# Expert tiles of two 64-row halves for the rows with attention

## The chip, the cores and the metric

The kernel runs on one core of one Trainium2 chip. The metric is device time in microseconds (us), the median over runs; the kernel before has 582.58 us (three runs, 581.49 to 583.02).

## The reference, cut to what matters

An input of 4 sequences of 1024 tokens, 128 wide, goes through a layer norm, a recurrent attention and a residual, and then through a second layer norm, a mixture of experts and a second residual. Only every third of the last positions gets an attention output (`out3[:, -N:]` of a stack of two zeros and the output); all other tokens keep `x`. The mixture is:

```
logits = x @ w_router.T
_, top_idx = jax.lax.top_k(logits, TOP_K)          # TOP_K = 1 of E = 16
scores = jax.nn.sigmoid(logits) * mask
masked_inputs = scores.T[:, :, None] * x[None, :, :]
gate_up = jnp.einsum('eth,ehf->etf', masked_inputs, gate_up_proj)   # 128 -> 2 x 256
gate, up = jnp.split(gate_up, 2, axis=-1)
expert_out = jnp.einsum('etf,efh->eth', up * jax.nn.silu(gate), down_proj)  # 256 -> 128
shared = jax.nn.silu(x @ w_gate.T) * (x @ w_up.T) @ w_down.T
```

All data are 32-bit floats. Each token goes through one expert of 16, and through the shared part.

## The kernel before, in words

The tokens are held in two sets. OTHERS are the rows without attention, two thirds of all; their routing and experts lie beside the recurrence. MIXED are the 1368 rows with attention; they can be routed only after the attention is done, so they come last in the program, from about 482 us on.

For a set, the rows are sorted by expert with a scatter in DRAM into tiles of 128 rows, each of which has one expert. Since an expert's rows seldom fill its last tile, the number of tiles is fixed for the worst case, (1368 - 16) // 128 + 16 = 26 for MIXED; slots without a token hold a row whose token number is out of bounds, and are dropped when the results are scattered. The tiles are worked on in pairs (U = 2), so MIXED takes 13 pairs, as RUNS[2]. The program of each engine is written out by hand; semaphores alone order the engines. For pair k the steps are:

- SyncE (SP) loads the pair's rows from `slot_rows` (4 buffers deep, `load_rows`), and between the loads sends the finished rows of OTHERS to the output (`store_others`, 20 of them).
- TensorE (PE) transposes the two tiles (`x_transposes`, line 2241), ScalarE (ACT) copies them out of PSUM (line 1055); PE multiplies each tile with its expert's gate and up weights (`gate_up`, line 2247, 512 columns wide: one matrix product is two records in the trace). The expert's number is read into a PE register from the table `te` (line 2232, TENSOR_LOAD), and the weights `gu` and `dw` of all 16 experts lie in SBUF; the register sets where in them the product reads.
- ACT applies the silu to the gate half (line 1061); VectorE (DVE) multiplies by the up half (`gate`, line 1582).
- PE transposes the product in four parts (`h_transposes`, line 2254), ACT copies it (line 1065), PE multiplies with the down weights (`down`, line 2264, four products of 128 columns).
- DVE adds the residual (`add_base`, line 1906); GpSimd (POOL) scatters the two tiles to the output rows (line 1410).

The loop is shifted: in pair k PE does, in this order, `gate_up` of tile 0 of pair k+1, `h_transposes` of pair k, `gate_up` of tile 1 of pair k+1, `x_transposes` of pair k+2, `down` of pair k. In PSUM a tile's gate and up result fills one bank on all 128 partitions.

One other place of the kernel uses a part of PE's columns: `output` (line 2341) reads the attention out with stationary operands 32 columns wide, whose results go to four different groups of 32 partitions, in turn.

Of the kernel before, what the change touches and what calls it, by code (L numbers as in the profile page):

```python
# [9 lines left out]
ALU = mybir.AluOpType  # L10
# [8 lines left out]
P = 128  # L19
# [14 lines left out]

U = 2


class Tokens:


    def __init__(self, name, rows, valid):
        self.name, self.rows = name, rows
        self.n = len(rows)

        self.need = (valid - E) // P + E
        self.tiles = -(-self.need // U) * U
        self.groups = [(4 * g, min(4 * g + 4, self.n)) for g in range(-(-self.n // 4))]
# [8 lines left out]

OTHERS = Tokens("others", [j for j in range(ROWS) if j % 3], 2 * B * (N // 3))
MIXED = Tokens("mixed", [j for j in range(ROWS) if j % 3 == 0], B * NOUT)

# [13 lines left out]
def constants():  # L73

    p = np.arange(P)
    parts = {}
    parts["ident"] = np.eye(P)
    parts["block"] = (p[:, None] // HD == p[None, :] // HD)
    parts["minus"] = -1.0 * parts["block"]
    parts["heads"] = (p[:, None] // HD == np.arange(H)[None, :])  # L80
    parts["diag8"] = (p[:, None] % HD == np.arange(HD)[None, :])
    parts["pair"] = np.concatenate([np.zeros((P, H)), parts["heads"], np.zeros((P, H))], 1)
    parts["before"] = (p[:, None] < p[None, :])
    parts["ones"] = np.ones((P, P))
# [11 lines left out]
    parts["tile_rows"] = np.tile(P * np.arange(OTHERS.tiles)[None, :], (P, 1))  # L96
# [125 lines left out]
def build(nc, a, out, xs, ys, scr):  # L222

    ctx = ExitStack()
    with ctx:
# [133 lines left out]
        for t in (MIXED, OTHERS):  # L359
# [22 lines left out]
            if t is MIXED:  # L382
                q["r_te"], q["r_tf"] = take(t.tiles * E), take(t.tiles)
            else:
# [16 lines left out]

            q["te"] = sb("te_" + t.name, [1, t.tiles // U * 4], I32)


# [14 lines left out]
        def xT_shared(t, g):  # L419
# [13 lines left out]
        e_row = steps[:].rearrange("p a b c -> p (a b c)")[:, L1 * 5 * P:L1 * 5 * P + DEEP * U * (2 * D + 1)  # L433
                                                           ].rearrange("p (b u d) -> p b u d", b=DEEP, u=U)
        e_to = sb("e_to", [P, MIXED.tiles // U, U], I32)
        e_y = sb("e_y", [P, 2, U, P])
# [25 lines left out]
        def b_out_of(b):  # L462
# [21 lines left out]
        s_gat, s_fin, s_out = two("s_gathered"), sem("s_final"), sem("s_out")  # L484
        s_to, s_sent = sem("s_e_tokens"), two("s_e_sent")
        s_rv, s_rg = sem("s_route_vector"), sem("s_route_gpsimd")
        s_row = [sem(f"s_e_rows{b}") for b in range(DEEP)]
# [10 lines left out]
                Run(OTHERS, BESIDE, both - BESIDE, BESIDE, ((BESIDE + 1) // 2, BESIDE // 2)),  # L498
                Run(MIXED, 0, MIXED.tiles // U, both, ((BESIDE + 1) // 2 + both - BESIDE, BESIDE // 2))]
        block = ctx.enter_context(nc.Block())  # L500

# [91 lines left out]
        def _(sp):  # L593
# [161 lines left out]

            stores = [(b, part) for b in range(B) for part in range(5)]
            for k in range(DEEP):
                load_rows(k)
            for k in range(2, run.n):
# [4 lines left out]
                if k >= 3:  # L764
                    for b, part in stores[2 * k - 6:2 * k - 4]:
                        store_others(b, part)
# [648 lines left out]
        def _(dve):  # L1415
# [40 lines left out]

            def tile_bases(q):

                en = lambda ap: ap.rearrange("p (e n) -> p e n", e=E)
                link(V.tensor_scalar(q["r_ni"], q["r_sum"], float(P - 1), None, ALU.add))  # L1460
                link(V.tensor_scalar(q["r_ni"], q["r_ni"], 7, 7, ALU.logical_shift_right, ALU.logical_shift_left))
                link(V.tensor_copy(q["r_nt"], q["r_ni"]))
# [3 lines left out]
            def route_part(part):  # L1466
# [21 lines left out]
                if part == 8:  # L1488
                    dve.wait_ge(*taken("totals", 0))
                    link(V.tensor_reduce(q["r_sum"], en(q["r_tot"])[:, :, 1:], AX.X, ALU.add))  # L1490
                    tile_bases(q)
                    settle()
# [18 lines left out]
            def route(t):  # L1511
# [27 lines left out]
                settle()  # L1539
                tile_bases(q)  # L1540
                settle()
# [11 lines left out]
                te = q["r_te"][0:1].rearrange("p (m e) -> p m e", e=E)  # L1553
                link(V.tensor_tensor(te, q["r_ti"][0:1].unsqueeze(1).to_broadcast([1, t.tiles, E]),
                                     c["tile_rows"][0:1, 0:t.tiles].unsqueeze(2).to_broadcast([1, t.tiles, E]), ALU.is_le))
                link(V.tensor_reduce(q["r_tf"][0:1], te, AX.X, ALU.add))
                V.tensor_scalar(q["te"][:].rearrange("p (m u) -> p m u", u=4)[:, :, 0:U],
                                q["r_tf"][0:1].rearrange("p (m u) -> p m u", u=U), float(E - 1), None, ALU.min
                                ).then_inc(s_te, 1)
# [321 lines left out]

            route(MIXED)
            for g in range(1, len(MIXED.groups)):
                for k in (0, 1):
# [35 lines left out]
        def _(pe):  # L1920
# [323 lines left out]
            def gate_up(run, i, k, b, u):  # L2244
                ex = pe.snap(then[u], min_val=0, max_val=E - 1)
                pe.wait_ge(s_ex, i + (k + run.g0 + 1))
                T.matmul(b_gu(run, b)[u], e_xT[:, b, u], gu[:, bass.ds(ex * (2 * F), 2 * F)],  # L2247
                         start=True, stop=True).then_inc(s_eg, 1)
# [9 lines left out]
            def down(run, i, k, of):  # L2258
                ex = [pe.snap(r, min_val=0, max_val=E - 1) for r in of]
                pe.wait_ge(s_eo, i + (k + run.g0 + (0 if run is RUNS[2] and (type(i) is not int or i + k) else 1)))  # L2260
                pe.wait_ge(s_ehc, i + (k + run.g0 + 1))
                for u in range(U):
# [173 lines left out]
```

## Time and profile before

| | |
|---|---|
| timed, median of 3 runs | 582.58 us (581.49 to 583.02) |
| profiled execution, first to last instruction (span) | 578.3 us |
| TensorE clock granted, mean over the span | 0.991 |
| busy: PE / DVE / ACT / POOL | 513.8 / 465.3 / 275.4 / 391.1 us |
| stretch of the MIXED pairs on PE | about 517 to 569 us |
| last scatter issued on POOL | 571.7 us |

The profiled execution's own time is its span; the timed median is 4.3 us above that, which is launch and end around the first and last instruction. Busy time is the sum of an engine's records, and matrix products overlap in them. In the last stretch PE's records stand almost without gaps, while the other engines wait part of the time.

### The profile page before, as it was taken

Reading aid. Unit: us, or ns where it says so; the run is one execution under the profiler, and the core shown is the slowest. Engines: PE = TensorE matmul, PEld = TensorE weight load, DVE = VectorE, ACT = ScalarE, POOL = GpSimd, SP = SyncE. Lnnn points to the kernel's source line nnn. Section 1 sums busy time; section 2 is a strip of 40 time slices with the busy share of each in tenths; the row PEclk is TensorE's granted clock in tenths of the full one; section 3 lists DMA queues with packets and bytes.
Section 4 is the critical chain, followed back from the end, with each engine's and each line's share of the span. In section 5 each row is a group of like instructions: output and inputs, shape, how many; then the busy total and the mean of one; then the engine's idle time right before and its main releaser. Section 6 shows DMA issues by size and latency. Waiting matters only on the chain.

```text
span 578.3 us, 7106 instructions
## 1 busy us (share of the span) xinstructions
PE 513.8 (89%) x1883; PEld 272.4 (47%) x1883; DVE 465.3 (80%) x782; ACT 275.4 (48%) x579; POOL 391.1 (68%) x401
## 2 busy tenths in 40 slices
PE   3799999999999999889888898989999999789992
PEld 2544434445554534344355555544554346446552
DVE  4889999998999999999788898589999888524331
ACT  3657655455554645333254266554554435614341
POOL 3288788978787878875697433347767767576554
PEclk9999999999999999999899999999999999999997
DMA  6910125930000378000261123311100001143440
GB/s 173 213 48 18 37 66 143 302 97 1 1 0 1 96 237 284 0 1 1 61 168 38 47 57 93 97 36 29 36 28 10 10 1 47 64 151 104 109 115 0
DMA packets 42411, 43.65 MB, mean 75 GB/s; under 512 B 4776, under 2 KB 35622, under 8 KB 41992
## 3 DMA queue, kind: packets, MB, share of 16 engines
q1 hardware_dynamic: 38212, 36.66, 23.6%
q0 software_dynamic: 3120, 6.09, 3.7%
q10 hardware_dynamic: 1040, 0.43, 0.3%
q8 instruction: 17, 0.28, 0.2%
q14 instruction: 22, 0.18, 0.1%
HBM read 24.79 MB, written 19.37 MB: 76 GB/s over the span
## 4 chain that ended last, share of the span: by engine, by line
PE 60%; DVE 18%; issue 8%; POOL 6%; ACT 5%; DMA 2%; POOLq 0%; SPq 0%; DVEq 0%; ACTq 0%
PE ps L2247 9%; DVE grown L1696 6%; PE ps L2196 6%; PE ps L2264 5%; PE ps L2206 5%; PE ps L2197 5%; POOL grown L1293 4%; DVE ps L1730 3%; PE ps L2305 3%; PE ps L1952 3%; PE ps L2308 3%; PE ps L2306 3%; PE ps L2178 2%; PE ps L2254 2%; PE ps L2164 2%
## 5 line engine op out<-in xcount | busy, mean ns | idle before, releaser
L1696 DVE TENSOR_TENSOR grown<-ps,steps 128x1536 f32<-128x1536 f32 x64 | 112.2, 1752 | 1.7
L1293 POOL TENSOR_TENSOR grown<-grown 128x512 f32<-128x512 f32 x64 | 80.6, 1268 | 41.7 <-DVE grown L1718 41.1
L2196 PE MATMUL ps<-grown,cst 128*128 128x512 f32 x128 | 69.4, 624 | 11.9 <-DVE grown L1696 11.5
L2247 PE MATMUL ps<-steps 128*128 x128 | 65.8, 610 | 5.6 <-issue 4.9
L1038 ACT ACTIVATE uv<-ps 128x512 f32<-128x512 f32 x64 | 38.1, 597 | 65.5 <-DVE grown L1718 64.1
L1172 POOL TENSOR_TENSOR uv<-uv,steps 128x512 f32<-128x512 f32 x64 | 67.5, 1075 | 0.0
L2197 PE MATMUL ps<-grown,cst 128*128 128x512 f32 x128 | 66.1, 598 | 0.0
L2206 PE MATMUL ps<-uv,cst 128*128 128x512 f32 x128 | 60.4, 594 | 0.1
L1381 POOL TENSOR_TENSOR early<-state,qT 128x512 f32<-128x512 f32 x22 | 37.7, 1712 | 32.2 <-DVE state L1710 32.2
L1582 DVE TENSOR_TENSOR e_h<-rk,ps 128x256 f32<-128x256 f32 x64 | 25.3, 418 | 36.9 <-PE ps L2254 20.1
L1718 DVE TENSOR_TENSOR grown<-ps,steps 128x512 f32<-128x512 f32 x64 | 43.5, 680 | 5.6 <-PE ps L2196 5.0
L1724 DVE TENSOR_TENSOR ps<-ps,steps 128x512 f32<-128x512 f32 x64 | 44.2, 691 | 1.8 <-PE ps L2197 1.7
L1730 DVE TENSOR_TENSOR ps<-ps,grown 128x512 f32<-128x512 f32 x60 | 41.6, 693 | 4.2 <-POOL grown L1293 3.1
L1061 ACT ACTIVATE rk<-ps 128x256 f32<-128x256 f32 x64 | 23.9, 384 | 39.6 <-PE ps L2247 38.7
L2196 PEld LDWEIGHTS ps<-grown,cst 128*128 128x128 f32 x128 | 21.7, 191 | 43.2 <-DVE grown L1696 30.8
L1410 POOL DMA_INDIRECT out<-e_y,e_to x26 | 25.8, 991 | 21.8 <-DVE e_y L1906 17.5
L2197 PEld LDWEIGHTS ps<-grown,cst 128*128 128x128 f32 x128 | 24.6, 192 | 31.2 <-issue 31.2
L2264 PE MATMUL ps<-steps,e_hT 128*128 x256 | 35.9, 283 | 3.4 <-ACT e_hT L1065 3.4
L2206 PEld LDWEIGHTS ps<-uv,cst 128*128 128x128 f32 x128 | 24.2, 190 | 30.9 <-issue 29.8
L1358 POOL COPY early<-early 128x32 f32<-128x32 f32 x63 | 20.8, 338 | 24.9 <-DVE early L1801 24.5
L2264 PEld LDWEIGHTS ps<-steps,e_hT 128*128 128x128 f32 x256 | 31.5, 191 | 9.9 <-issue 8.9
L1110 ACT ACTIVATE uv<-steps,cst 128x128 f32<-128x128 f32 x88 | 30.6, 511 | 8.4 <-PE ps L2308 8.4
(258 smaller groups left out, 1045.8 us busy)
## 6 DMA issues: line engine op xcount, KB each, us to landing
steps<-gate_up_proj SPq DMA_DIRECT2D x1, 4096.0 KB, 15.6
slot_rows<-no_row SPq DMA_DIRECT2D x1, 3469.5 KB, 15.8
steps<-slot_rows SPq DMA_DIRECT2D x13, 257.0 KB, 3.0
xs_others<-zeros SPq DMA_DIRECT2D x1, 2496.0 KB, 10.9
steps<-xs_others SPq DMA_DIRECT2D x19, 128.0 KB, 2.2
ys_others<-e_y SPq DMA_DIRECT2D x19, 128.0 KB, 1.8
early<-chain_m SPq DMA_DIRECT2D x4, 512.0 KB, 6.3
xf<-x SPq DMA_DIRECT2D x4, 495.0 KB
```

What stands on the lines that cost most here:

```text
L1038: S.activation(ucopy[:, h], bank[2 * h + 1], ACT.Copy).then_inc(s_uc[h], 1)
L1172: return G.tensor_tensor(wide(dst, w), wide(src, w), per_col(tile, k, 1, h, w), ALU.mult)
L1293: G.tensor_tensor(decayed[:, h], decayed[:, h], work[:, h, 1], ALU.add).then_inc(s_add[h], 1)
L1696: V.tensor_tensor(grown[:, :, h].rearrange("p e (x w) -> p e x w", w=HD), st, per_col(tile, FF, 3, h, HD), ALU.mult).then_inc(s_prod[h], 1)
L1718: V.tensor_tensor(wide(work[:, h, 1], HD), wide(ps[h][:, 1], HD), per_col(tile_of(i), PP, 1, h, HD), ALU.mult).then_inc(s_uterm[h], 1)
L1724: V.tensor_tensor(wide(bank[2 * h], HD), wide(bank[2 * h], HD), per_col(tile_of(i), K, 1, h, HD), ALU.mult).then_inc(s_term[h], 1)
L1730: V.tensor_tensor(dst, bank[2 * h], decayed[:, h], ALU.add).then_inc(s_state[h], 1)
L2196: T.matmul(bank[2 * h + 1], c["block"], work[:, h, 1], start=True, stop=True).then_inc(s_usum[h], 1)
L2197: T.matmul(bank[2 * h], c["minus"], work[:, h, 0], start=True, stop=True).then_inc(s_red[h], 1)
L2206: T.matmul(bank[4 + h], c["ident"], vterm[:, h], start=i in (0, L1), stop=i + 1 in (L1, NT)).then_inc(s_ba[h], 1)
L2247: T.matmul(b_gu(run, b)[u], e_xT[:, b, u], gu[:, bass.ds(ex * (2 * F), 2 * F)], start=True, stop=True).then_inc(s_eg, 1)
L2264: ins = T.matmul(b_y(run, k % 2)[:, u * D:(u + 1) * D], e_hT[:, u, f * P:(f + 1) * P], dw[:, bass.ds(ex[u] * F + f * D, D)], start=(f == 0 ...
```

## The change

MIXED's tiles get two halves of 64 rows (`SUB`), each with an expert of its own (`subs_of = 2`). The worst case is then (1368 - 16) // 64 + 16 = 37 halves, rounded up to 40, in 20 tiles or 10 pairs. OTHERS keep tiles of one expert. Each `gate_up` product becomes two, one for the lower 64 rows into PSUM partitions 0 to 63 and one for the upper into 64 to 127; each still streams 512 columns of weights. `down` becomes eight products of 128 columns in place of four. The lower half reads its expert's weights where they lie, by register, as before. The upper half's weights are copied by DVE to a fixed place (`w_gu_mixed`, `w_dw_mixed`, two buffers each), and the upper product reads them there after a wait on `s_upper`. DVE reads the experts' numbers into registers of its own for this. The routing rounds each expert's rows to 64 instead of 128, and the table of experts covers 40 halves. SP sends three stores of OTHERS after each load instead of two.

```diff
-MIXED = Tokens("mixed", [j for j in range(ROWS) if j % 3 == 0], B * NOUT)
+MIXED = Tokens("mixed", [j for j in range(ROWS) if j % 3 == 0], B * NOUT, 2)
...
+        def upper_copied(run, k, down):
+
+            if not down:
+                return max(2 * k, 1)
+            return min(2 * k + 3, 2 * run.n)
...
+            def upper_gate_up(k):
+
+                if k >= 2:
+                    dve.wait_ge(s_eg, (k - 1 + RUNS[2].g0) * U)
+                for u, ex in enumerate(upper_experts(dve, RUNS[2], k, expert)):
+                    ins = V.tensor_copy(w_gu_mixed[:, k % 2, u], gu[:, bass.ds(ex * (2 * F), 2 * F)])
+                ins.then_inc(s_upper, 1)
+
+            def upper_down(k):
+
+                if k >= 2:
+                    dve.wait_ge(s_ey, k - 1 + RUNS[2].g0)
+                for u, ex in enumerate(upper_experts(dve, RUNS[2], k, expert)):
+                    ins = V.tensor_copy(w_dw_mixed[:, k % 2, u], dw[:, bass.ds(ex * F, F)])
+                ins.then_inc(s_upper, 1)
...
+            upper_gate_up(0)
+            upper_gate_up(1)
+            upper_down(0)
             dve.wait_ge(s_gat[0], 16 * AHEAD)
...
             def pair(i, k, ahead):
+                if ahead > 1:
+                    upper_gate_up(k + 2)
                 if ahead:
                     gate(RUNS[2], i, k + 1, (k + 1) % 2)
+                if ahead:
+                    upper_down(k + 1)
                 add_base(i, k)
...
+                T.matmul(b_gu(run, b)[u][0:SUB], e_xT[:, b, u, 0:SUB], gu[:, bass.ds(ex * (2 * F), 2 * F)],
+                         start=True, stop=True)
+                if not u:
+                    pe.wait_ge(s_upper, upper_copied(run, i + k, False))
+                T.matmul(b_gu(run, b)[u][SUB:], e_xT[:, b, u, SUB:], w_gu_mixed[:, (i + k) % 2, u],
                          start=True, stop=True).then_inc(s_eg, 1)
...
+                pe.wait_ge(s_upper, upper_copied(run, i + k, True))
                 for u in range(U):
+                    y = b_y(run, k % 2)[:, u * D:(u + 1) * D]
                     for f in (0, 1):
-                        ins = T.matmul(b_y(run, k % 2)[:, u * D:(u + 1) * D], e_hT[:, u, f * P:(f + 1) * P],
-                                       dw[:, bass.ds(ex[u] * F + f * D, D)], start=(f == 0), stop=(f == 1))
+                        T.matmul(y[0:SUB], e_hT[:, u, f * P:f * P + SUB], dw[:, bass.ds(ex[u] * F + f * D, D)],
+                                 start=(f == 0), stop=(f == 1))
+                        ins = T.matmul(y[SUB:], e_hT[:, u, f * P + SUB:(f + 1) * P],
+                                       w_dw_mixed[:, (i + k) % 2, u, f * D:(f + 1) * D], start=(f == 0), stop=(f == 1))
```

On PE, one of the middle MIXED pairs stood in the program like this before (ISA rows set registers; TENSOR_LOAD reads the experts' numbers; sizes are partitions x columns of the result):

```order
L2232 TENSOR_LOAD te_mixed
L2247 ISA
L2247 MATMUL ps<-steps 128x512
L2254 MATMUL ps<-cst,e_h 128x128 x4
L2247 ISA
L2247 MATMUL ps<-steps 128x512
L2241 MATMUL ps<-cst,steps 128x128 x2
L2259 ISA
L2264 ISA
L2264 MATMUL ps<-steps,e_hT 128x128
```

In the changed program the same pair begins so (lines 2302 and 2306 are the lower and upper gate and up products, 2332 and 2334 the lower and upper down products):

```order
L2283 TENSOR_LOAD te_mixed
L2302 ISA
L2302 MATMUL ps<-steps 64x512
L2306 MATMUL ps<-steps 64x512
L2313 MATMUL ps<-cst,e_h 128x128 x4
L2302 ISA
L2302 MATMUL ps<-steps 64x512
L2306 MATMUL ps<-steps 64x512
L2292 MATMUL ps<-cst,steps 128x128 x2
L2318 ISA
L2332 ISA
L2332 MATMUL ps<-steps,e_hT 64x128
```

Each product of 128 rows has become two of 64 rows that stand next to each other; the transposes between them still use all 128 columns.

On DVE, two middle pairs held only these rows before:

```order
L1582 TENSOR_TENSOR e_h<-rk,ps 128x256 x2
L1906 TENSOR_TENSOR e_y<-ps,steps 128x256
L1582 TENSOR_TENSOR e_h<-rk,ps 128x256 x2
L1906 TENSOR_TENSOR e_y<-ps,steps 128x256
```

One pair of the changed program (line 1607 is `gate`, 1953 `add_base`):

```order
L521 TENSOR_LOAD te_mixed
L522 ISA
L1916 COPY steps<-steps 128x512
L1916 ISA
L1916 COPY steps<-steps 128x512
L1607 TENSOR_TENSOR e_h<-rk,ps 128x256 x2
L521 TENSOR_LOAD te_mixed
L522 ISA
L1924 COPY steps<-steps 128x256
L1924 ISA
L1924 COPY steps<-steps 128x256
L1953 TENSOR_TENSOR e_y<-ps,steps 128x256
```

Two loads of expert numbers and four copies have come in around the same three instructions; the copies for the gate and up products serve the pair after the next, those for the down products the next pair.

## Rows read from the trace of the kernel before

**Rows 1.** The page's first line.
```profile
span 578.3 us, 7106 instructions
```

**Rows 2.** Chain that ended last, MIXED pairs: start us, length us, engine, tile, line.
```profile
523.93 1.12 PE ps L2247 x2
525.05 0.44 PE ps L2254 x4
525.49 0.86 PE ps L2247 x2
526.35 0.22 PE ps L2241 x2
526.57 0.97 PE ps L2264 x8
527.53 0.17 issue
...
542.91 0.81 issue
...
562.91 1.12 PE ps L2247 x2
```

**Rows 3.** Busy us of a stretch: PE, PEld, DVE, ACT, POOL (records), clock, DMA.
```profile
523.93:562.91 38.98, 36.17 (x180) 23.23 (x181) 13.87 (x32) 16.39 (x40) 21.86 (x30) 1.00 0.46 116
```

**Rows 4.** The same chain at its end.
```profile
566.55 0.43 DVE e_y L1906
...
567.83 0.98 POOL out L1410
```

**Rows 5.** Timeline of PE around the products of 32 columns: start us, length us.
```profile
454.00 3.79 PE L2341 MATMUL ps<-early,cst 128*32 128x512 f32 x16
457.71 1.13 PE L2305 MATMUL ps<-grown,cst 128*128 128x512 f32 x2
458.68 1.02 PE L2306 MATMUL ps<-grown,cst 128*128 128x512 f32 x2
...
462.11 1.02 PE L2308 MATMUL ps<-uv,cst 128*128 128x512 f32 x2
463.06 3.78 PE L2341 MATMUL ps<-early,cst 128*32 128x512 f32 x16
...
476.25 2.91 PE L2341 MATMUL ps<-early,cst 128*32 128x256 f32 x32
479.09 0.51 PE L2358 MATMUL ps<-wout_router,wnat 128*128 128x144 f32 x2
```

**Rows 6.** Timeline of weight loads in the first of these stretches.
```profile
454.88 0.15 PEld L2341 LDWEIGHTS ps<-early,cst 128*32 128x32 f32 x4 [0.73 <-issue]
455.78 0.15 PEld L2341 LDWEIGHTS ps<-early,cst 128*32 128x32 f32 x4 [0.75 <-issue]
```

**Rows 7.** Line 2232: ns min/median/max of one, first and last start.
```profile
L2232 PEldq TENSOR_LOAD <-te_mixed x13: 532/537/1112, 508.8 to 562.1; - x13
```

**Rows 8.** DVE's groups by form: busy us, mean ns of one | idle before.
```profile
L1582 DVE TENSOR_TENSOR e_h<-rk,ps 128x256 f32<-128x256 f32 x64 | 25.3, 418 | 36.9 <-PE ps L2254 20.1 <-ACT rk L1061 15.2 <-issue 1.6
L1906 DVE TENSOR_TENSOR e_y<-ps,steps 128x256 f32<-128x256 f32 x13 | 5.5, 425 | 6.4 <-PE ps L2264 6.4
L1658 DVE COPY ps<-cst 128x512 f32<-128x512 f32 x2 | 1.3, 690 | 0.2 <-ACT steps L828 0.2
L1804 DVE COPY early<-early 128x128 f32<-128x128 f32 x1 | 0.3, 268 | 0.0
```

**Rows 9.** Timeline of DVE and POOL ahead of the MIXED pairs.
```profile
498.26 0.69 DVE L1567 TENSOR_TENSOR uv<-grown,ps 128x512 f32<-128x512 f32 x1 [0.36 <-ACT grown L992]
...
511.54 0.97 POOL L1187 DMA_INDIRECT slot_rows<-early,slots_mixed  x1 [0.30 <-issue]
...
514.14 2.09 DVE L1889 TENSOR_TENSOR xf<-xf,early 128x1280 f32<-128x1280 f32 x2 [5.42 <-DMA slot_rows<-early,slots_mixed]
```

**Rows 10.** Groups of POOL from 517 to 567 us.
```profile
L1410 POOL DMA_INDIRECT out<-e_y,e_to x22 | 21.8, 992 | 19.2 <-DVE e_y L1906 15.9 <-issue 3.4
```

More of the change, by code:

```diff
@@ L35, with __init__ @@
 U = 2
+SUB = P // 2
 class Tokens:
-    def __init__(self, name, rows, valid):
+    def __init__(self, name, rows, valid, subs_of):
         self.name, self.rows = name, rows
         self.n = len(rows)
-        self.need = (valid - E) // P + E
-        self.tiles = -(-self.need // U) * U
+        self.subs_of = subs_of
+        self.need = (valid - E) // (P // subs_of) + E
+        self.tiles = -(-self.need // (subs_of * U)) * U
+        self.subs = subs_of * self.tiles
         self.groups = [(4 * g, min(4 * g + 4, self.n)) for g in range(-(-self.n // 4))]
@@ L54, in __init__ @@
         self.t, self.first, self.n, self.g0, self.base = t, first, n, g0, base
-OTHERS = Tokens("others", [j for j in range(ROWS) if j % 3], 2 * B * (N // 3))
-MIXED = Tokens("mixed", [j for j in range(ROWS) if j % 3 == 0], B * NOUT)
+OTHERS = Tokens("others", [j for j in range(ROWS) if j % 3], 2 * B * (N // 3), 1)
+MIXED = Tokens("mixed", [j for j in range(ROWS) if j % 3 == 0], B * NOUT, 2)
 def row_valid():
@@ L382, in build @@
             if t is MIXED:
-                q["r_te"], q["r_tf"] = take(t.tiles * E), take(t.tiles)
+                q["r_te"], q["r_tf"] = take(t.subs * E), take(t.subs)
             else:
@@ L485, in build @@
         s_to, s_sent = sem("s_e_tokens"), two("s_e_sent")
+        s_upper = sem("s_upper_weights")
         s_rv, s_rg = sem("s_route_vector"), sem("s_route_gpsimd")
@@ L499, in build, with upper_experts @@
                 Run(MIXED, 0, MIXED.tiles // U, both, ((BESIDE + 1) // 2 + both - BESIDE, BESIDE // 2))]
+        def upper_copied(run, k, down):
+            if not down:
+                return max(2 * k, 1)
+            return min(2 * k + 3, 2 * run.n)
+        def upper_experts(engine, run, k, regs):
+            engine.load(regs, fb[run.t.name]["te"][0:1, (k + run.first) * 4 + U:(k + run.first) * 4 + 2 * U])
+            return [engine.snap(r, min_val=0, max_val=E - 1) for r in regs]
         block = ctx.enter_context(nc.Block())
@@ L756, in _ @@
             stores = [(b, part) for b in range(B) for part in range(5)]
+            assert 3 * (run.n - 3) >= len(stores)
             for k in range(DEEP):
@@ L764, in _ @@
                 if k >= 3:
-                    for b, part in stores[2 * k - 6:2 * k - 4]:
+                    for b, part in stores[3 * k - 9:3 * k - 6]:
                         store_others(b, part)
@@ L1882, in _ @@
             route(MIXED)
+            expert = [dve.alloc_register(f"upper{u}") for u in range(U)]
+            dve.wait_ge(s_te, 1)
+            def upper_gate_up(k):
[10 more added lines that the diff above has]
+                ins.then_inc(s_upper, 1)
             for g in range(1, len(MIXED.groups)):
@@ L2246, in gate_up @@
                 pe.wait_ge(s_ex, i + (k + run.g0 + 1))
[L2247 removed]
+                if run.t is OTHERS:
+                    T.matmul(b_gu(run, b)[u], e_xT[:, b, u], gu[:, bass.ds(ex * (2 * F), 2 * F)],
+                             start=True, stop=True).then_inc(s_eg, 1)
+                    return
+                T.matmul(b_gu(run, b)[u][0:SUB], e_xT[:, b, u, 0:SUB], gu[:, bass.ds(ex * (2 * F), 2 * F)],
[3 more added lines that the diff above has]
+                T.matmul(b_gu(run, b)[u][SUB:], e_xT[:, b, u, SUB:], w_gu_mixed[:, (i + k) % 2, u],
                          start=True, stop=True).then_inc(s_eg, 1)
@@ L2261, in down @@
                 pe.wait_ge(s_ehc, i + (k + run.g0 + 1))
+                if run.t is OTHERS:
+                    for u in range(U):
+                        for f in (0, 1):
+                            ins = T.matmul(b_y(run, k % 2)[:, u * D:(u + 1) * D], e_hT[:, u, f * P:(f + 1) * P],
+                                           dw[:, bass.ds(ex[u] * F + f * D, D)], start=(f == 0), stop=(f == 1))
+                    ins.then_inc(s_ey, 1)
+                    return
+                pe.wait_ge(s_upper, upper_copied(run, i + k, True))
                 for u in range(U):
+                    y = b_y(run, k % 2)[:, u * D:(u + 1) * D]
                     for f in (0, 1):
-                        ins = T.matmul(b_y(run, k % 2)[:, u * D:(u + 1) * D], e_hT[:, u, f * P:(f + 1) * P],
-                                       dw[:, bass.ds(ex[u] * F + f * D, D)], start=(f == 0), stop=(f == 1))
+                        T.matmul(y[0:SUB], e_hT[:, u, f * P:f * P + SUB], dw[:, bass.ds(ex[u] * F + f * D, D)],
+                                 start=(f == 0), stop=(f == 1))
+                        ins = T.matmul(y[SUB:], e_hT[:, u, f * P + SUB:(f + 1) * P],
+                                       w_dw_mixed[:, (i + k) % 2, u, f * D:(f + 1) * D], start=(f == 0), stop=(f == 1))
                 ins.then_inc(s_ey, 1)
```

27 lines of the change are left out of this document (17 added, 10 removed).

## Prediction

> **What bounds the kernel now.** I read the page first for the span, 578.3 us [rows 1], then followed the chain of work that ended last into the stretch that the change touches. There it is PE, one piece behind the other: the gate and up products of tile 0 (1.12 us with the stall ahead of their weights), four transposes (0.44), the products of tile 1 (0.86), two transposes (0.22), the down products (0.97), and a short "issue" gap before the next pair, 0.17 us in one pair and 0.81 in the worst [rows 2]. So a pair costs what PE needs for it. Pair 1 starts at 523.93 and pair 11 at 562.91 [rows 2]: ten pairs in 38.98 us, 3.90 each. In that stretch DVE is busy for 13.87 us and POOL for 21.86 [rows 3], so both have room. At the very end the chain leaves PE through `add_base` to POOL's last four scatters [rows 4]; that tail is the same for the last two pairs of any number of pairs, and I leave it as it is.
>
> The sum is made on the span of the profiled execution; the timed median is 4.3 us above it, and I take that difference as unchanged. So a saving is subtracted from 582.58.
>
> **What the change removes.** Three pairs of thirteen. Every pair but the last holds the products of the pair that follows, so twelve full pairs become nine: 3 x 3.90 = 11.7 us.
>
> **What it adds to each pair that stays.** Let P be the new length of a full pair. Then the saving is 11.7 - 9 x (P - 3.90), less what the start costs.
>
> *The two halves of a product.* A gate and up product was two records of 512 columns, 0.86 us [rows 2]; it becomes four, two for each half. No row shows 64 columns. Both ends: if the halves run beside each other it stays near 0.86; if one behind the other, it is 1.72. The nearest row is `output`, whose products have 32 columns of the stationary operand and go to four different partition groups in turn. Sixteen records of 512 columns took from 454.00 to 457.71, 3.71 us [rows 5]; one behind the other, at 0.43 each, they would take 6.9. The weight loads show how: they come in fours, 454.88 and 455.78 [rows 6], so four records pass in 0.90. Four records are what one changed product has, so I take 0.90 in place of 0.86. For the down products, 32 records of 256 and 128 columns (16 each, 6144 columns in all) took from 476.25 to 479.09 [rows 5], 0.46 ns per column; 16 records of 128 columns are then 0.94, against 0.97 now. The halves of `down` thus cost nothing, if they do run side by side; the price of losing that is in the third rival.
>
> *Changing between part and whole of the array.* The transposes still use 128 columns, so PE changes over four times a pair (after tile 0's products, before tile 1's, after them, before `down`). The rows show both directions: into the narrow form, 462.11 to 463.06 is 0.95 where a product takes 0.86, so 0.09; out of it, four rounds of 0.90 end 0.11 before 457.71, and the product that follows takes 0.97 to 458.68 instead of 0.86 [rows 5], so 0.22. Two of each are 0.62.
>
> *The gap at the pair's start.* Now 3.90 less the five pieces at their plain length (0.86 + 0.44 + 0.86 + 0.22 + 0.97 = 3.35) leaves 0.55 a pair for the gap and the weights loaded behind it. Part of it is PE's read of the expert numbers, 0.54 us and up to 1.11 [rows 7]. In the changed pair `down` starts later after its operand is ready, since tile 1's products and two changes stand before it, so PE's sequencer can read ahead under it. The bounds are 0 and 0.55; I take the middle, 0.28.
>
> P = 2 x 0.90 + 0.44 + 0.22 + 0.94 + 0.62 + 0.28 = 4.30, with 4.02 and 4.57 as ends. The loss is 9 x 0.40 = 3.6.
>
> *DVE.* Each pair gains two reads of expert numbers and four copies. A 128x512 copy is bounded by the copy of 128x128 within SBUF, 0.27, and the 128x512 copy into PSUM, 0.69; a 128x256 copy by 0.27 and the 0.43 of other 128x256 work [rows 8]. With two `gate` (0.42) and one `add_base` (0.43) [rows 8] and two reads at 0.54 [rows 7] a pair is 2 x 0.69 + 2 x 0.43 + 0.84 + 0.43 + 1.07 = 4.58 at the upper end and 1.08 + 0.84 + 0.43 + 1.07 = 3.42 at the lower. PE's 4.30 lies between, nearer the upper, but the reads can run under the instruction before them (0.43 twice), which leaves 3.7 even with slow copies. So I price the copies at nothing: the cover is PE's pair. Behind the copies stand `gate` (PE's next four transposes wait for it) and `add_base` (POOL's scatter waits). PE's own wait on the copies, with all of PE queued behind it, is for copies made one pair earlier, so it passes.
>
> *The start.* Six copies and three reads lie ahead of 514.14, where DVE now idles 5.42 us [rows 9]; at the upper prices they take 4 x 0.69 + 2 x 0.43 + 3 x 0.54 = 5.2. They fit. But POOL's last scatters, which end at 512.51 [rows 9] and are on the chain, now run beside DVE's copies; no row shows what that does. From below nothing; from above the length of the three copies that fall on two scatters, 2.0. Most rows of POOL beside DVE show scatters near 0.98 [rows 4, 10], so I take 0.4; the first products' change into the narrow form adds 0.1. The larger expert table (640 entries for 416) is followed by DVE's wait of 0.36 for ACT [rows 9] and costs nothing. The shorter fill of empty slots and SP's three stores per load (20 stores as before) are off the chain, covered by loads that run four buffers ahead.
>
> The sum: 11.7 - 3.6 - 0.5 = 7.6 us saved, so 575.0. With P at 4.02 and no hold of POOL it is 10.5 (572.1); with P at 4.57 and 2.1 at the start 3.6 (579.0).
>
> **Rivals.**
> *DVE or POOL sets the pace.* If the reads on DVE do not overlap and copies are slow, its pair is 4.6, and some 0.3 of waits for silu between them make 4.9: 11.7 - 9.0 - 0.5 = 2.2 saved, 580.4. The same could come from POOL: per pair it is busy 2.19 [rows 3] with 0.31 of issue gaps (3.4 over 11 [rows 10]); if each scatter had to stand still for DVE's copies (2.24 at most), 4.7, and 578.7 to 581. For it speaks that DVE's upper sum exceeds PE's; against it that these bounds add up the worst of all prices.
> The Trainium skill, SBUF — State Buffer, section "SBUF: two separate sides", says why POOL could stand still: DVE and GpSimd share a port pair under an exclusive lock, a copy of 32-bit data within SBUF takes it, and GpSimd cannot write the descriptors of its transfers meanwhile. That rule speaks against this change in particular, as it puts exactly such copies beside scatters; no run here shows it yet.
>
> *The halves run one behind the other.* Then each gate and up product costs 1.72 and `down` 1.94, P is 2 x 1.72 + 0.66 + 1.94 + 0.62 + 0.28 = 6.94, and the change loses 9 x 3.04 + 2.2 - 11.7 = 17.9: about 600. It decides from P = 3.90 + 11.2 / 9 = 5.14 on. For it: a register now gives the lower half's address, which no narrow product of this kernel has. Against it: the rounds of four records in `output`, unless their gain came from having four groups and two give none.
>
> *The changes over cost more than shown* (0.9 in place of 0.62, say, with the full gap): P = 4.9, no more than 2 us saved, within the measurement. A change within 0.3% (1.7 us) of no change is about what a measurement of this kernel can't tell.
>
> **How the numbers follow.** PE paces as summed, 572.1 to 579.0: 0.58. DVE or POOL paces, or the changes cost more, 578.7 to 583: 0.22, of which 0.10 lies within 0.3% of before. Halves one behind the other, or a slower pace beyond 5.14: 0.15. Better than 572: 0.05. The predicted time is the first case's 575.0. The range from 571.5 to 583.0 leaves out the serial case and little else. Faster by over 0.3%: 0.75; within 0.3%: 0.10; slower by over 0.3%: 0.15.
>
> **What would show it.** In the changed kernel's trace: starts of pairs 4.3 apart, 4.0 to 4.6; four records of a gate and up product passing in 0.9; changes of 0.1 and 0.2 around the transposes; no long wait of PE for DVE's copies; copies between 0.27 and 0.69; scatters on POOL still near 1.0. It is wrong if line 2306's records start 0.86 after line 2302's, if PE waits on `s_upper` or `gate` in each pair, or if scatters grow by a copy's length.

## The result, and the profile of the changed kernel

The changed kernel takes 572.06 us (median, 571.16 to 572.62) against 582.67 for the kernel before in the same session: a ratio of 0.9824, 95% interval 0.9806 to 0.9841, which is 10.3 us saved, 9.3 to 11.3 (the two medians by themselves lie 10.6 apart). The prediction was 7.6 saved, 575.0, with 572.1 to 579.0 for the case that TensorE paces as summed; the measured time stands at the fast edge of that case. The direction and the engine that sets the pace were right; most of the prices were too high.

The page's first line, which answers to [rows 1]:
```profile
span 570.7 us, 7245 instructions
```
Span against span gives 7.6 us, the predicted number to the digit, and the timed runs give 10.3. That agreement is an accident of two single executions; the second group of experiments shows where it comes from. It also sets right a number from ahead of the prediction: the 4.3 us between the span of the kernel before and its timed median were put down to launch and end, and taken as unchanged. Every run lists its time and its span, and they differ by 1.8 (572.5 and 570.7 in this profile). The other 2.5 mean that the profiled execution was a faster one than the timed ones; in the changed kernel the whole difference is 1.4.

The chain that ended last, in the MIXED pairs (start us, length us, engine, tile, line), answers to [rows 2]. L2302 and L2306 are the lower and the upper half of a gate and up product, L2313 and L2292 the transposes, L2332 the lower half of `down`:
```profile
526.92 0.54 PE ps L2302
...
527.89 0.59 PE ps L2313 x4
528.48 0.57 PE ps L2302
...
529.06 0.42 PE ps L2302
...
529.49 0.37 PE ps L2292 x2
529.86 0.25 PE ps L2332
...
530.12 0.10 PE ps L2332
...
530.88 0.48 PE ps L2302
...
550.83 0.29 issue
...
555.19 0.61 PE ps L2302
```
Pair 1 starts at 526.92, pair 8 at 555.19: 28.27 / 7 = 4.04 us a pair, against 3.90. The "issue" piece that stood in every pair of before is there twice, 0.10 (at 542.79) and 0.29. Each piece behind a change between narrow and whole array is 0.15 longer than its plain length: 0.59 for four transposes of 0.44, 0.57 for a product of 0.42, 0.37 for 0.22, 0.25 for 0.10. That is about the length of a weight load: behind such a change the load starts with the product that needs it (at 528.41, 0.13 long), while within one form the next load starts under the product ahead of it (in the kernel before at 535.58, under the product that starts at 535.47).

The timeline of TensorE at the start of pair 1 (start us, length us) shows the halves side by side:
```profile
526.81 0.64 PE L2302 MATMUL ps<-steps 128*64 x1
526.82 0.64 PE L2306 MATMUL ps<-steps 128*64 128x512 f32 x1
...
527.29 0.59 PE L2302 MATMUL ps<-steps 128*64 x1
527.30 0.59 PE L2306 MATMUL ps<-steps 128*64 128x512 f32 x1
```
The upper record starts 0.01 behind the lower one, and the next two 0.48 later. Groups of DVE and POOL (busy us, mean ns of one | idle before), against [rows 8, 10]:
```profile
L1916 DVE COPY steps<-steps 128x512 f32 x20 | 7.6, 423 | 2.4 <-issue 1.9
L1924 DVE COPY steps<-steps 128x256 f32 x20 | 5.4, 309 | 3.9 <-issue 2.2 <-PE ps L2334 1.7
...
L1435 POOL DMA_INDIRECT out<-e_y,e_to x20 | 20.3, 1017 | 18.6 <-DVE e_y L1953 15.6 <-issue 3.0
L1417 POOL CAST e_to<-steps 128x2 int32<-128x2 f32 x10 | 3.0, 313 | 0.0
```
Busy time of the stretch from pair 1 to pair 8 (PE, PEld, DVE, ACT, POOL, clock, DMA), against [rows 3]:
```profile
526.92:555.19 28.27, 27.89 (x212) 13.03 (x212) 17.85 (x51) 12.10 (x28) 16.20 (x21) 1.00 0.50 127
```
DVE is busy for 17.85 / 7 = 2.55 us a pair, POOL for 2.3: neither sets the pace.

### The profile page after: what moved, and what is told of

Same layout as the page of the kernel before. It is cut to its first block, busy times and chain, and to the rows that moved or that the text cites. A ratio compares the mean times of both kernels' runs of the same rounds, so it can differ in the third digit from the quotient of the medians.

```text
span 570.7 us, 7245 instructions
## 1 busy us (share of the span) xinstructions
PE 507.8 (89%) x1949; PEld 262.5 (46%) x1949; DVE 473.2 (83%) x813; ACT 271.2 (48%) x567; POOL 386.3 (68%) x392
## 4 chain that ended last, share of the span: by engine, by line
PE 59%; DVE 19%; issue 7%; POOL 6%; ACT 5%; DMA 2%; SPq 0%; POOLq 0%; DVEq 0%; ACTq 0%
DVE grown L1721 6%; PE ps L2299 5%; PE ps L2247 5%; PE ps L2257 5%; PE ps L2248 5%; POOL grown L1318 4%; PE ps L2302 4%; DVE ps L1755 3%; PE ps L2375 3%; PE ps L2003 3%; PE ps L2324 3%; PE ps L2378 3%; PE ps L2376 3%; PE ps L2229 3%; PE ps L2313 2%
## 5 line engine op out<-in xcount | busy, mean ns | idle before, releaser
L2247 PE MATMUL ps<-grown,cst 128*128 128x512 f32 x128 | 68.5, 616 | 12.3 <-DVE grown L1721 11.9
L2248 PE MATMUL ps<-grown,cst 128*128 128x512 f32 x128 | 65.4, 592 | 0.0
L1607 DVE TENSOR_TENSOR e_h<-rk,ps 128x256 f32<-128x256 f32 x58 | 22.7, 416 | 21.9 <-ACT rk L1086 16.3
L2299 PE MATMUL ps<-steps 128*128 x76 | 38.4, 606 | 2.4 <-issue 1.9
L1086 ACT ACTIVATE rk<-ps 128x256 f32<-128x256 f32 x58 | 21.6, 384 | 34.2 <-PE ps L2306 20.6
L1826 DVE TENSOR_REDUCE early<-early 128x32 f32<-128x288 f32 x63 | 28.5, 453 | 6.4 <-POOL early L1383 4.3
L1197 POOL TENSOR_TENSOR grown<-state,steps 128x512 f32<-128x512 f32 x22 | 31.5, 1448 | 2.4 <-DVEq L1835 2.4
L1435 POOL DMA_INDIRECT out<-e_y,e_to x20 | 20.3, 1017 | 18.6 <-DVE e_y L1953 15.6
```

The source lines that it names most:

```text
L1197: return G.tensor_tensor(wide(dst, w), wide(src, w), per_col(tile, k, 1, h, w), ALU.mult)
L2247: T.matmul(bank[2 * h + 1], c["block"], work[:, h, 1], start=True, stop=True).then_inc(s_usum[h], 1)
L2248: T.matmul(bank[2 * h], c["minus"], work[:, h, 0], start=True, stop=True).then_inc(s_red[h], 1)
```

## The experiments

### What the halves cost

**Whole products on 20 tiles.**
```diff
-                if run.t is OTHERS:
+                if True:
                     T.matmul(b_gu(run, b)[u], e_xT[:, b, u], gu[:, bass.ds(ex * (2 * F), 2 * F)],
```
(the same in `down`, and no copies). 

> The 20 tiles of the changed kernel, but each product whole again: all 128 rows of a tile take the lower half's expert (so the upper halves' outputs use the wrong expert's weights), no copies, no change between part and whole of the array. Theory A, the form of the halves costs what the changes between narrow and whole array and the longer products cost, less the gap that vanished: pairs of 3.90 us as before, so 9 x 0.14 = 1.3 us faster than the changed kernel, about 570.8. Theory B, the gap at a pair's start was never TensorE's to give and vanishes with fewer pairs in any form: pairs of about 3.4, 566 to 567. Theory C, VectorE or GpSimd sets the pace at 4.0: the same time as the changed kernel, 572.

Measured: 571.19 us, ratio 0.9808 (0.979 to 0.9825), and pairs of 3.74 to 3.80 where nothing disturbs, 3.93 on average (527.19 to 554.69 over seven). Theory A: the three pairs alone give 11.2 us, and the halves take about 1 of it back. That 1 is an estimate: the intervals of the two runs overlap, and it is the distance of the pairs that speaks for it, 9 x (4.04 - 3.93) = 1.0.

**Halves on 26 tiles.**
```diff
+        if subs_of > 1:
+            self.tiles = 26
         self.subs = subs_of * self.tiles
```


> The changed kernel with the tile count of before, 26 tiles of two halves each, thirteen pairs in place of ten. Theory A, the halves cost 0.14 us in each pair that has the next pair's products and some 0.5 us at the start, and the whole gain comes from the three pairs that are gone: 572.1 + 3 x 4.04 = 584.2, that is 1.6 us slower than before. Theory B, the gain comes from elsewhere too (a start that is shorter, loads or stores placed better): 581 or less. Theory C, the halves cost more over many pairs than over ten: 586 or more.

Measured: 584.53, ratio 1.0043 (1.0027 to 1.0058), 2.5 us slower than before. Pairs 1 to 11 start at 525.36 to 566.08, 4.07 apart; twelve times 0.17 is 2.0. Theory A: the form by itself is a small loss, and the whole gain is in the pairs that are gone.

**Both halves in the same columns.**
```diff
-                T.matmul(b_gu(run, b)[u][SUB:], e_xT[:, b, u, SUB:], w_gu_mixed[:, (i + k) % 2, u],
+                T.matmul(b_gu(run, b)[u][0:SUB], e_xT[:, b, u, SUB:], w_gu_mixed[:, (i + k) % 2, u],
```
(and in `down`, where a tile's two upper products now also follow its two lower ones). 

> The changed kernel with both halves of a product in the same half of the array: the upper rows' products write partitions 0 to 63 as well (so the upper halves' outputs are not computed). Theory A, the halves ran beside each other because they stood in different column groups; in the same one they run one behind the other: 1.7 us for a gate and up product in place of 0.85 and 1.8 for the down products in place of 0.9, a pair 2.6 longer, 6.6, and with some 2 more at the start and the end 572.1 + 9 x 2.6 + 2.6 = 598. Theory B, 64 columns of the array cost half of 128 wherever they stand: pairs near 4.1 and 572 to 573.

Measured: 594.67, ratio 1.0212 (1.0189 to 1.0235). The chain of one pair:
```profile
530.08 0.86 PE ps L2302 x2
530.94 0.86 PE ps L2306 x2
531.80 0.59 PE ps L2313 x4
532.38 1.00 PE ps L2302 x2
533.39 0.86 PE ps L2306 x2
534.24 0.37 PE ps L2292 x2
```
Now 0.86 stands for each half, and pairs are 6.42 apart (their row transposes start at 527.75 to 572.72 over seven). So it is the two column groups that let the halves share the time; 64 columns by themselves cost what 128 do. Theory A, with pairs and time a little below its 6.6 and 598. This is the prediction's rival of halves one behind the other, 6.94 there; the loss is 12 us against the kernel before, and for the gate and up products it was avoided by the place of the output alone.

**No copies.**
```diff
-                T.matmul(b_gu(run, b)[u][SUB:], e_xT[:, b, u, SUB:], w_gu_mixed[:, (i + k) % 2, u],
+                T.matmul(b_gu(run, b)[u][SUB:], e_xT[:, b, u, SUB:], gu[:, 0:2 * F],
...
-            upper_gate_up(0)
-            upper_gate_up(1)
-            upper_down(0)
```


> The changed kernel without VectorE's copies and its reads of the upper halves' experts: the upper half of every product reads the weights of expert 0 where they lie (so the upper halves' outputs use the wrong expert's weights), and TensorE's waits on the copies go. Theory A, TensorE alone sets the pace and the copies lie under it: pairs still start 4.04 us apart and the time stays within 1.5 us of the changed kernel's 572.1. Theory B, the copies cost something, by VectorE's time in each pair or by a hold of GpSimd's work while a copy runs: nine pairs shorter by at least 0.2 us each or pair 1 starting at least 1 us sooner, 570 or less. In either case the casts of GpSimd, 313 ns on average in the changed kernel and 212 before, fall back to about 212 if it is the copies that lengthen them, and stay near 313 if not.

Measured: 571.40, ratio 0.9821 (0.9805 to 0.9837), the ratio of the changed kernel, and pairs of 4.05 (525.69 to 554.04 over seven). GpSimd's casts:
```profile
L1417 POOL CAST e_to<-steps 128x2 int32<-128x2 f32 x10 | 2.0, 211 | 0.0
```
They are back from 313 ns to 211, and the scatters of `out` from 1017 to 994. So the copies do hold GpSimd, by 0.10 a cast and 0.02 a scatter on average, and it costs no time: GpSimd waits 15.6 us for `e_y` in the changed kernel. The scatters that are held are three at whose start a copy was running and had 0.24 to 0.32 us to go: they took 1.09 to 1.23, and the same three without copies 0.98 to 1.03. The rival with GpSimd standing still for whole copies, 4.7 us a pair, is far off. Theory A. The rule that the prediction named from the Trainium skill (SBUF — State Buffer, section "SBUF: two separate sides"), an exclusive lock of the port pair, agrees with the longer casts.

### Where 3 us lay between the profiles and the clocks

**Second profiles of both kernels**, unchanged. 

> The kernel before, unchanged, for a second profile. In its first profile TensorE's granted clock was 1.00 from 488 to 526 us; in that of the changed kernel it was 0.59 from 492 to 496 and 0.50 from 520 to 523. Theory A, such a drop comes to some executions of either kernel, and the first profile of before happened to have none: the second shows a stretch below 1.00 near 492 or near 520 in about half of the cases and then a span of 579.5 to 581. Theory B, the drop belongs to the change: again 1.00 throughout and 578.3.

> The changed kernel, unchanged, for a second profile. Theory A, the drop of the granted clock near 520 comes to some executions and not to others: pair 1 starts at 526.8 with it, as in the first profile, and near 525 without it, and the span is 569 without it. Theory B, the drop belongs to the change: again 0.50 near 520, pair 1 at 526.8, span 570.7. In either case the distance of the pairs is 3.9 to 4.3 us, 4.04 on average.

**Products of zeros in two pauses of TensorE**, in the changed kernel and in that of before.
```diff
+                    if t is MIXED and g == 0:
+                        pe.wait_ge(s_fa, n)
+                        keep_busy(7, 3, HALF)
                     pe.wait_ge(s_fh, 2 * n + 2)
...
-            keep_busy(1, 9, HALF)
+            keep_busy(1, 10, HALF)
+            keep_busy(1, 1, HALF // 2)
```


> The changed kernel with products of zeros, whose results nothing reads, in two pauses of TensorE: three of 512 columns in the 2.8 us ahead of the first down products of the shared expert (493.26), and one and a half more behind the nine ahead of the first row transposes (518.11). Theory A, the drops of the granted clock follow these pauses: 1.00 from 488 to 526 us in the profile, pair 1 no later than 525.0, and 1.5 to 3.3 us faster than the changed kernel's 572.1, 569 to 570.5. Theory B, the drops have another cause: they are seen again, and the time is 572 or, with the added products in the way of the row transposes, 0.3 more.

> The kernel before with the products of zeros in the two pauses of TensorE, as in the run fill (three of 512 columns ahead of the first down products of the shared expert, one and a half more ahead of the first row transposes). Theory A, the drop of the granted clock near 492 comes to most executions of either kernel (9 of the 10 so far, without fill 7 of 8): the kernel before gains 1.3 to 2.5 us as well, 579.5 to 581, and the clock is 1.00 from 488 to 526. Theory B, only the changed kernel loses time to the clock: 582.

(The count "9 of the 10" in this expectation is wrong: it was 7 of the 8 profiles without the fill.) Measured: the second profiles have spans of 579.6 (before) and 569.1 (changed), and pair 1 of the changed kernel starts at 524.53. With the fill the changed kernel takes 569.82, ratio 0.9787 (0.9766 to 0.9808), and the kernel before 580.21, ratio 0.9968 (0.9958 to 0.9977). Two stretches of five profiles; after the busy times of the engines stand the granted clock (third number from the end), DMA share and GB/s. The changed kernel, first profile:
```profile
492.00:496.00 4.00, 2.74 (x13) 2.75 (x14) 2.38 (x7) 3.96 (x9) 1.80 (x2) 0.59 0.18 49
...
520.00:524.00 4.00, 4.00 (x13) 0.94 (x10) 1.15 (x3) 0.79 (x3) 3.12 (x4) 0.57 0.23 64
```
Its second profile:
```profile
492.00:496.00 4.00, 2.91 (x13) 2.91 (x14) 2.25 (x6) 3.95 (x9) 1.63 (x2) 0.57 0.17 49
...
520.00:524.00 4.00, 4.00 (x26) 1.57 (x24) 2.25 (x6) 2.44 (x6) 3.37 (x6) 1.00 0.22 59
```
The kernel before, first profile:
```profile
492.00:496.00 4.00, 2.17 (x17) 2.08 (x18) 2.97 (x10) 3.95 (x10) 2.07 (x3) 1.00 0.20 50
...
520.00:524.00 4.00, 3.77 (x20) 2.28 (x18) 1.90 (x5) 2.02 (x5) 2.54 (x6) 1.00 0.21 55
```
Its second profile:
```profile
492.00:496.00 4.00, 2.40 (x11) 2.41 (x12) 2.69 (x8) 3.95 (x10) 1.90 (x2) 0.71 0.17 49
...
520.00:524.00 4.00, 4.00 (x15) 2.01 (x14) 1.26 (x3) 2.12 (x6) 3.08 (x4) 1.00 0.42 127
```
The changed kernel with the fill:
```profile
492.00:496.00 4.00, 3.75 (x22) 2.44 (x21) 3.01 (x9) 3.95 (x10) 1.90 (x2) 1.00 0.19 49
...
520.00:524.00 4.00, 4.00 (x32) 1.87 (x30) 2.41 (x9) 2.11 (x5) 2.54 (x6) 1.00 0.18 51
```
The clock has two levels, 2.4 and 1.2 GHz, and a mean such as 0.59 is a stretch with both. Without the fill it fell near 492 in 10 of 11 profiles and near 520 in 5 of 11, two of these with whole products; with the fill in none of three. The first profile of before, on which the prediction was made, is the only one without a fall near 492. What a fall costs shows in the products behind the first pause, in the changed kernel:
```profile
493.26 3.42 PE L2229 MATMUL ps<-wT,uv 128*128 128x128 f32 x16 [2.82 <-DVE uv L1592]
```
The same sixteen took 2.05 in the first profile of before. Near 520 the first product of tile 0 and that of the next pair start 5.01 apart (519.43, 524.44) where the clock fell, and 3.32 apart (518.84, 522.16; with the fill 518.00, 521.32) where it didn't. Like with like, the profiles agree with the timed runs: one fall each, 579.6 to 569.1; no fall, 578.0 (before with the fill) to 567.7. That is 10.5 and 10.3. The falls follow the pauses (2.82 us; 1.46 and 0.57 around one short group of transposes) and go when the pauses are filled, so theory A holds in all four runs, and it holds for both kernels: 2.2 us of the changed one (its intervals with and without the fill just overlap), 1.9 of the one before. Near 492 the change has no part in it. Near 520 that isn't shown: the kernel before fell there in neither of its two profiles, and in the one with the early read of the next group. The Trainium skill (TensorE: Matmul & The Clock Gate, section "What's actually happening") says that the clock is gated by how busy the engine has been; by that rule the fill is the remedy, and the rows agree, with a clock of 1.00 in both stretches.

### The gap at a pair's start

**The expert numbers read one pair earlier**, in the kernel before and in the changed one.
```diff
-                        next_experts(run, i, k + 1)
+                        if run.t is MIXED and k:
+                            for u in range(U):
+                                pe.reg_mov(now[u], then[u])
+                                pe.reg_mov(then[u], soon[u])
+                        else:
+                            next_experts(run, i, k + 1)
...
                     if ahead > 1:
+                        if run.t is MIXED:
+                            read_soon(run, k + 2)
                         x_transposes(run, i, k + 2, k % 2, loaded(i, k + 2))
```


> The kernel before with one thing changed in its MIXED pairs: TensorE reads the expert numbers of pair k + 2 into two further registers ahead of the row transposes of pair k, not at the start of pair k + 1. Theory A, the gap at a pair's start (0.34 from the end of the down products to the next product at 535.47) is this read, which begins 0.51 behind the start of the down products and is not over when they end; ahead of them it is hidden, pairs go from 3.90 to about 3.5 and twelve of them save 4 to 5 us: 577 to 578.5. Theory B, the gap belongs to the order of the products or the load of their weights: pairs of 3.9 and 582, as before.

> The same earlier read of the expert numbers in the changed kernel. Theory A, here the read already lies under the down products (it begins 0.12 behind their start and is over before they end, 529.90 to 530.48), so nothing is to be had but the rare pair whose read takes 1.0: 571 to 572.1, pairs of 3.92 but for one. Theory B, the gap is not the read but something else that the halves hide or not: also 572.1, but then the same read in the kernel before gains nothing either. Theory C, the read now holds up the addresses of the down products: pairs of 4.1 or more and 573 to 574.

Measured: the kernel before falls to 576.03, ratio 0.989 (0.9869 to 0.9911), 6.4 us; the changed one to 570.64, ratio 0.9798 (0.9778 to 0.9818), some 1.5 us below it without the early read, with intervals that overlap. The chain of before with the early read:
```profile
526.75 0.86 PE ps L2252 x2
527.61 0.44 PE ps L2259 x4
528.05 0.86 PE ps L2252 x2
528.91 0.22 PE ps L2246 x2
529.13 0.97 PE ps L2269 x8
530.09 0.86 PE ps L2252 x2
```
3.34 us, just the five plain lengths that the prediction added up to 3.35, and none of its ten pairs is longer than 3.44 (526.59 to 560.12, 3.35 on average). So the 0.55 was this read, with the weights that were loaded behind it, and nothing else. Why most of it went in the changed kernel can be seen from where the read stood (ns min/median/max, first and last start). Before, at one pair's start, the down products and the read:
```profile
L2264 PE MATMUL ps<-steps,e_hT x8: 275/275/349, 534.2 to 535.0; 128*128 x8
```
```profile
L2232 PEldq TENSOR_LOAD <-te_mixed x1: 532/532/532, 534.7 to 534.7; - x1
```
After:
```profile
L2332 PE MATMUL ps<-steps,e_hT x8: 272/273/323, 529.8 to 530.6; 128*64 x8
```
```profile
L2283 PEldq TENSOR_LOAD <-te_mixed x1: 575/575/575, 529.9 to 529.9; - x1
```
Before, the read begins 0.5 behind the first down product, and the next product waits for it. In the changed kernel it begins 0.1 behind, since the sequencer has worked out the addresses of `down` ahead of it, under tile 1's product (its register operations of line 2332 start from 529.2 to 529.6; those of line 2264 in the kernel before from 534.0 to 534.5, beside the down products themselves). The read still sets the start of most pairs: the next product starts 0.25 behind the end of the read in 9 of 11 pairs before (535.47 is one) and in 6 of 8 of the changed kernel (530.73 is one), and 0.27 to 0.40 behind it in the others. It only ends sooner.

With the early read the changed kernel's pairs are 3.85 (526.30 to 553.23 over seven) and even; one of them from its chain:
```profile
526.90 0.42 PE ps L2307
...
527.33 0.59 PE ps L2318 x4
527.92 0.57 PE ps L2307
...
528.93 0.37 PE ps L2297 x2
529.30 0.25 PE ps L2337
...
530.75 0.42 PE ps L2307
```
Against 3.85, a pair without the early read is 0.04 to 0.20 longer where the read takes 0.54 to 0.62, and 0.3 to 1.1 where it takes 0.7 to 1.6 (two such pairs of seven in each profile). Theory A for the kernel before, which gained more than the 4 to 5 that A gave it; in the changed one the gain of 1.5 is more than A's 0 to 1.1, since the read didn't lie wholly under `down`.

With the early read in both kernels, the change is worth some 5.4 us by the medians (576.03 to 570.64), not 10.3: three pairs of 3.35 are gone, and the nine that stay are 0.50 longer, 10.1 less 4.5. The other 4.9 of the 10.3 were the read's: 3 x 0.55 in the pairs that went, 9 x 0.36 in those that stayed.

### A faster version

**All transposes of a pair first, then all narrow products**, two changes a pair in place of four.
```diff
+                    if run.t is MIXED:
...
+                        h_transposes(run, i, k)
+                        if ahead > 1:
+                            pe.wait_ge(s_ex, i + (k + run.g0 + 2))
+                            x_transposes(run, i, k + 2, k % 2, None)
+                        if ahead:
+                            for u in range(U):
+                                gate_up(run, i, k + 1, (k + 1) % 2, u)
+                        down(run, i, k, now if ahead else then)
+                        return
```
(ScalarE's pieces in the same order). 

> The changed kernel with another order in each pair of TensorE: first the four transposes of the hidden rows, then the two of the input rows, then both narrow gate and up products, then the narrow down products; ScalarE's pieces follow in that order. TensorE then changes between narrow and whole array twice a pair in place of four times. Theory A, each change costs 0.1 to 0.2 us and nothing else is in the way: pairs of about 3.7 in place of 4.04, 9 x 0.31 = 2.8 us faster than the changed kernel, about 569.3. Theory B, the order of before hid something: the transposes of the hidden rows now stand right behind the down products and wait for VectorE's product (0.42) behind ScalarE's silu (0.38), or the transposes of the input rows wait for a load of the row buffers, and pairs are 4.0 or longer: 572 or more. Theory C, GpSimd or VectorE is already close to the pace: pairs stop at 3.9, 571.

Measured: 571.09, ratio 0.9814 (0.9799 to 0.983): not told apart from the changed kernel. Four pairs are 3.55 long, but the others 4.02 to 4.46, since the row transposes now come sooner than their rows:
```profile
531.83 0.41 PE L2300 MATMUL ps<-cst,steps 128*128 128x128 f32 x2 [0.72 <-DMA steps<-slot_rows]
```
Theory A is right on TensorE's work and theory B on the pace.

**The same with five row buffers and the fill.**
```diff
-        DEEP = 4
+        DEEP = 5
...
```
(and a semaphore for the fifth buffer). 

> The other order of a pair (all transposes first, then all narrow products) with both fills of the pauses, and five row buffers in place of four, so that each row load starts one pair earlier. With four buffers the starts of pairs were 3.55 apart in four pairs of eight and 4.02 to 4.46 in the others, where the row transposes waited up to 0.72 for a load. Theory A, TensorE's own work is 3.55 a pair and the loads were the rest: 3.55 to 3.7 on average, 9 x 0.4 = 3.6 under the changed kernel from the pairs and 1.5 to 3 from the fills, 565.5 to 567.5. Theory B, the loads wait for something else than a free buffer (SyncE's stores ahead of them): pairs stay at 3.75 on average and the time at 568 to 570. Theory C, GpSimd (about 2.6 us a pair with its casts and scatters) or VectorE (about 3.6 with copies and reads of experts) takes over: pairs of 3.7 or more with TensorE waiting for `gate` or `add_base`.

Measured: 568.22, ratio 0.9758 (0.9737 to 0.9779), 14.1 us faster than before and the fastest of all. Pairs are 3.55 to 3.56 but for one of 4.85, in which the row transposes waited 1.10 us for a row load; the average is 3.74 (521.84 to 548.03 over seven). So theory A on the pairs but for that one, and the time is theory B's; whether the late load stood behind SyncE's stores isn't shown. Of the 14.1 us, 12.4 are there with the fill alone (569.82); the order and the fifth buffer add 1.7, with intervals that overlap, and weren't run apart. The early read together with this order wasn't tried.

## Why the prediction came out as it did

**What held.** TensorE set the pace before and after. The three pairs were worth 11.7 (whole products on 20 tiles: 11.2, 10.2 to 12.2). The halves run side by side. DVE's copies, 0.42 and 0.31, cost nothing, and TensorE never waited for them. None of the rivals happened in the changed kernel; DVE and POOL had less to do in a pair than TensorE, 2.55 and 2.3 us.

**What missed: the sizes, nearly all on one side.** The even pairs of the changed kernel with the early read give the terms without a gap:

| term of P | predicted | measured |
|---|---|---|
| two gate and up products | 2 x 0.90 | 2 x 0.86 |
| transposes | 0.44 + 0.22 | 0.44 + 0.22 |
| `down` | 0.94 | 0.87 |
| four changes | 0.62 | 4 x 0.15 = 0.60 |
| gap | 0.28 | 0.19 (4.04 less 3.85) |
| P | 4.30 | 4.04 |

A gate and up product in two halves costs nothing against the whole one, and `down` even 0.10 less (0.97 whole). The prediction's 0.90 came near 0.86 by luck. In `output` the four records of a round start together, and each of them takes the whole 0.90 until the next round (ns min/median/max, first and last start of one round; a record of the changed product has 592 to 643):
```profile
L2341 PE MATMUL ps<-early,cst x4: 1064/1065/1066, 454.0 to 454.0; 128*32 128x512 f32 x4
```
The changed product's four records go two by two, 0.43 for each two. Why a record takes twice as long in `output` stays open. With these sizes the loss is 9 x 0.14 = 1.3 in place of 3.6. In the second profile, with a read of 1.6, P is 4.15 (524.53 to 553.61 over seven) and the loss 2.3, so 1.3 to 2.3.

The changes were right in sum and wrong in kind: 0.09 into the narrow form and 0.22 out of it were predicted, and it is 0.15 in both directions, as the chain's rows show. The Trainium skill (TensorEngine Tiling (Array Packing), section "Key Properties") says that a change of the tiling mode drains the engine; the rows agree, with 0.15 us lost at each change.

The gap was the step that most rested on a choice. The prediction took "the middle, 0.28" of its bounds, and its reason, that the sequencer can read ahead under `down`, was the right one. But it saw "part" of the gap in the read where all of it was, so that the reason should have led nearer the lower end; what is left, 0.19, is the read too.

**The start** was priced at 0.5 and cost nothing. The scatters of `slot_rows` keep 974 ns on average (972 without the copies), so no 0.4 of hold is there; in the second profiles pair 1 starts at 524.53 in the changed kernel and at 525.20 before, and GpSimd's first gather ahead of them stands 0.5 apart too (476.37, 476.88).

So 11.7 less 1.3 to 2.3 is 9.4 to 10.4, and 10.3 was measured: the mechanism of the sum held, and its loss of 3.6 and start of 0.5 were sized too high. That the two first profiles differ by the predicted 7.6 is chance: one fall of the clock (1.4) that before's profile lacked, and one more in the changed kernel's (1.7).

## What to carry to other kernels

Two narrow fp32 products with operands of their own cost here what one whole product costs, as their outputs lie in different column groups; each change between narrow and whole form costs 0.15 us, so group what is narrow, and then look whether the loads keep up. Where a gap stands between two pieces of the engine that sets the pace, look at what its sequencer executes there: a read of a number into a register was worth 6.4 us here, more than half of the whole change, and with the read out of the way the change itself is worth 5.4. And don't subtract one profile from another before the granted clock of both has been compared stretch by stretch.

## What was not expected of the hardware

- One read of two numbers into TensorE's registers takes 0.53 to 0.65 us as a rule and 0.7 to 1.6 now and then, and the product behind it in the queue starts 0.25 after its end.
- A cast of 128x2 on GpSimd goes from 211 ns to 313 on average beside DVE's fp32 copies within SBUF, and an indirect scatter from 994 to 1017.
- The granted clock fell after the same pause of 2.8 us in 10 executions of 11, and not in the eleventh.
